# A two-layer cross-attention kernel: TensorE writes a round's value products between the two transposes of the next rows

## The edit

A step `values_taken` is new. Of the old step `values`, VectorE's part (`aT` hi and lo) goes to the new name and is called where `values` was called; TensorE's part keeps the name `values`. In the first layer the call of `values` for round 0 moves up, from behind turn 1 to between turn 0 and turn 1. Everywhere else the two calls stand together.

```diff
@@ first_round @@
             if behind:
                 do["values"](b - 1, o, 1)
+                do["values_taken"](b - 1, o, 1)
...
@@ second_round, L == 0 @@
                     do["turn"](b + 2, s, 0)
                     do["turn_low"](b + 2, s, 0)
                     do["keep"](b + 2, s)
+                do["values"](b, s, 0)
+                if turned:
                     do["turn"](b + 2, s, 1)
                 if ahead:
                     do["mask"](b + 1, o, 0, 1)
                 if turned:
                     do["turn_low"](b + 2, s, 1)
-                do["values"](b, s, 0)
+                do["values_taken"](b, s, 0)
                 if behind:
                     do["finish"](b - 1, o)
                     do["store"](b - 1, o)
...
@@ VectorE @@
-                def values(b, s, r):
+                def values_taken(b, s, r):
                     hi, lo = (t[:, RC * r:RC * (r + 1), :] for t in aT[s if L else 0])
                     result = O[:, 0:RC * R].rearrange("p (c r) -> p c r", c=RC)
                     _, n = w.use("O")
```

More of the change, by code:

```diff
@@ L259 @@
 OPS = ("weights", "weights_ready", "weights_of", "weights_ready_of", "turn", "turn_low", "query", "key", "value", "turn_query", "context",
-       "turn_context", "scores", "mask", "exp", "normalise", "probs", "values", "output", "moments", "root",
+       "turn_context", "scores", "mask", "exp", "normalise", "probs", "values", "values_taken", "output", "moments", "root",
        "norm", "affine", "residual", "projected", "finish", "load", "keep", "store", "handover", "begin_middle",
@@ L576, in all_entries @@
             do["values"](B - 1, 1, 1)
+            do["values_taken"](B - 1, 1, 1)
             do["begin_middle"]()
@@ L1123, in _ @@
                                                turn_context=turn_context, scores=scores, mask=mask,
-                                               normalise=normalise, probs=probs, values=values, output=output,
+                                               normalise=normalise, probs=probs, values_taken=values_taken, output=output,
                                                norm=norm, finish=finish, moments=moments))
```

## The program it belongs to

```python
h = jnp.concatenate([x, latents], axis=1)
q = (latents @ q_w + q_b).reshape(b, k_len, NH, DH)
kv = (h @ kv_w + kv_b).reshape(b, p + k_len, NH, DH, 2)
kmat, v = (kv[..., 0], kv[..., 1])
attn = jnp.einsum('bkhd,bnhd->bhkn', q, kmat) / DH
attn = jnp.where(full_mask[:, None, None, :], attn, -jnp.inf)
attn = jax.nn.softmax(attn.astype(jnp.float32), axis=-1).astype(q.dtype)
attn_out = jnp.einsum('bhkn,bnhd->bkhd', attn, v).reshape(b, k_len, H)
attn_out = attn_out @ out_w + out_b + residual
out = rmsnorm(attn_out, postnorm_w)
```

## Where the time went without the edit

| | us |
|---|---|
| median of three runs | 1147.17 |
| the profiled execution's own time | 1147.63 |
| its span, first to last instruction | 1145.6 |
| the first attention's entries 0 to 13, from about | 38 to 422 |
| one entry of the loop | 27.6 |

### One profiled run, no edit

One profiled execution on the slowest core, in us unless ns is written; L12 is line 12 of the kernel. 1 busy time (PEld: TensorE's weight loads), 2 busy tenths in 40 slices (PEclk: granted clock), 3 DMA queues, 4 the chain that ended last, 5 costly groups with the idle time before them and its releaser, 6 DMA issues. The chain is left out here.

```text
span 1145.6 us, 27381 instructions
## 1 busy us (share of the span) xinstructions
PE 1078.2 (94%) x8976; PEld 914.1 (80%) x8976; DVE 694.2 (61%) x2690; ACT 647.9 (57%) x2204; POOL 315.7 (28%) x493
## 2 busy tenths in 40 slices
PE   5899999999999998499999999999988999999995
PEld 4788888888888887499999999998966787787773
DVE  4577777777777776572122122112236999999995
ACT  4445555555555554473333333333427999999994
POOL 1223333333333333100000000000001455555564
PEclk9899999999999999899999999999988999999999
DMA  8211111111111110185011010010211112211200
GB/s 289 77 40 49 50 49 50 60 59 58 56 53 48 48 46 10 50 276 154 1 56 55 0 55 36 18 55 1 74 37 59 47 65 80 78 48 69 78 22 29
DMA packets 65356, 71.16 MB, mean 62 GB/s; under 512 B 7057, under 2 KB 41105, under 8 KB 65297
## 3 DMA queue, kind: packets, MB, share of 16 engines
q1 hardware_dynamic: 65296, 70.42, 19.2%
HBM read 49.43 MB, written 20.97 MB: 61 GB/s over the span
## 5 line engine op out<-in xcount | busy, mean ns | idle before, releaser
L747 POOL TENSOR_TENSOR pr<-pr,rec 128x512 f32<-128x512 f32 x128 | 130.5, 1041 | 296.2 <-DVE rec L1019 296.2
L1568 ACT ACTIVATE staged<-staged,nmax 128x128 f32<-128x128 f32 x512 | 198.2, 397 | 1.5 <-DVE nmax L1656 1.5
L2018 ACT ACTIVATE g_m<-J,b_part_m 128x256 f32<-128x256 f32 x128 | 60.5, 473 | 217.6 <-PE J L175 213.2
L852 ACT ACTIVATE pr<-pr,nmax 128x256 f32<-128x256 f32 x256 | 126.7, 501 | 3.2 <-DVE nmax L1008 3.1
L1656 DVE CUSTOM_DVE_ANT_0 staged<-S,madd 128x128 f32<-128x128 f32 x512 | 114.1, 283 | 1.8 <-issue 1.7
L1999 POOL TENSOR_TENSOR resid_m<-resid_m,b_all_m 128x512 f32<-128x512 f32 x16 | 21.8, 1385 | 321.0 <-DMA resid_m<-in_x 321.0
L1568 ACT ACTIVATION_READ_ACCUMULATOR staged<-staged,nmax 128x1 f32 x512 | 100.6, 196 | 0.0
L175 PE MATMUL J<-uplo,uphi 128*128 128x256 f32 x768 | 99.8, 286 | 0.1
L175 PE MATMUL J<-uplo 128*128 128x512 f32 x384 | 97.4, 404 | 0.0
L1008 DVE CUSTOM_DVE_ANT_0 pr<-S,madd 128x256 f32<-128x256 f32 x256 | 92.5, 418 | 7.7 <-PE S L1214 7.6
L175 PEld LDWEIGHTS J<-uplo,uphi 128*128 128x128 f32 x768 | 93.9, 191 | 3.4 <-issue 2.8
(11 more groups left out here) (242 smaller groups left out, 2835.9 us busy)
## 6 DMA issues: line engine op xcount, KB each, us to landing
kept_c<-uplo SPq DMA_DIRECT2D x32, 256.0 KB, 2.8
staged<-in_L_xattn_mlp_w SPq DMA_DIRECT2D x16, 512.0 KB, 4.8
rows<-in_ctx SPq DMA_DIRECT2D x16, 256.0 KB, 2.8
rows<-in_x SPq DMA_DIRECT2D x16, 256.0 KB, 3.0
kept_n<-n_out SPq DMA_DIRECT2D x16, 256.0 KB, 2.3
n_in<-kept_n SPq DMA_DIRECT2D x16, 256.0 KB, 3.8
resid_m<-in_x SPq DMA_DIRECT2D x16, 256.0 KB, 2.9
kept_y<-y_out_m SPq DMA_DIRECT2D x16, 256.0 KB, 2.1
```

The source lines that it names most:

```text
L747: pool.tensor_tensor(part, part, by.unsqueeze(2).broadcast_to([P, per_bank, keys]), ALU.mult).then_inc(normed, 1)
L852: last = nc.scalar.activation(part, part, ACT.Exp, bias=nmax[slot][:, at], scale=-1.0, accum_out=den[slot][:, at])
L1568: last = nc.scalar.activation(pr[k][:, i, :], pr[k][:, i, :], ACT.Exp, bias=nmax[k][:, i:i + 1], scale=-1.0, accum_out=den[r][:, at:at + 1])
L2018: nc.scalar.activation(g[slot][:, :], J[j][:, 0:PR], ACT.Gelu_apprx_tanh, bias=b1_part[:, f, :]).then_inc(J_taken[j], 1)
```

## Timing with the edit

Change in run time: -0.81%.

The changed kernel takes 1138.07 us, the median of six runs (1134.93 to 1138.84), against 1146.24 us for the kernel before (six runs, 1142.06 to 1148.09). The ratio of the runs is 0.9919, 95% interval 0.9902 to 0.9935: 9.3 us less (7.5 to 11.2). The two medians by themselves lie 8.2 us apart. The forecast was 7.7 us less.

A forecast was written before the change was run, and what follows sets the result against it. TensorE was taken to bound the loop, stopping for value 1's bank; 13 x 0.58 + 0.14 = 7.7 us less gave 1139.5 us against the runs' median, in a range of 1136.5 to 1142.6.

The forecast's parts named there:

- What bounds: Loop stage, 58 to 450 us: TensorE bounds, busy 382.97 of 392 us; its 15 waits for value 1's addition total 7.1 us.
- The price of an entry: Loop entry, turn 0 to `finish` on TensorE: 2.68 us becomes 2.10, so an entry gains 0.58 us.
- my pattern: Turn 0 to `values` on TensorE: should take what turn 1 to `values` took before, 0.59 us.
- the term of 7.5 us: Thirteen loop entries at 0.58 us each; with 0.14 us for entry 0 the forecast gain was 7.7 us.
- Restart or drain: Weight loads ahead of `values`: 0.17 us idle stays if a tiling-mode drain; if a restart, an entry gains 0.75 us.
- The rival that counted on their going: Idle ahead of `values` was a restart after the wait and goes: 9.9 us gained, 1137.3 us; chance 0.08.
- Entry 0: First loop entry: 0.44 us would be gained, but the query waits for low 1, leaving 0.14 us.
- What is late next: Behind the turns: turn 1 starts 0.52 us later, its copy still precedes low 1 by 0.35 us, VectorE does not move.
- The cover at the query: Query behind low 1 in the loop: 0.27 us left; up to 0.85 us an entry gainable before this wait ends last.
- The wait at the query: Rival: low 1 0.5 us later holds the query, 4.6 us gained, 1142.6; 0.85 later, no gain; chance 0.14.
- the late turn: Rival: turn 1 held up behind `values` waiting for `pT` copies, 9 us lost, 1156 us; chance 0.08.

## Afterwards

### Why the prediction was right

The forecast of 1139.5 us, in a range of 1136.5 to 1142.6, met 1138.07. The mechanism held; one term was too small. Of the 1.4 us between forecast and result 0.9 come from the kernel before, whose median in six runs is 1146.24 and not the 1147.17 that I started from. The gain itself was 9.3 us by the ratio, 8.2 by the medians, and not 7.7.

- *What bounds.* TensorE set the pace and the wait for value 1's bank was the only stop in the loop that the list shows. The pair of kernels with half the addition shows it: 0.27 us an entry in the old order, nothing in the new.
- *The price of an entry.* I said 0.58 us; 0.72 was measured for the change, out of 0.74 between these two profiles. Step by step: turn 0 to `values` 0.59 by my pattern, 0.53 measured; `values` to turn 1 1.01 and 1.01; turn 1 to `finish` 0.50 and 0.49. A fourth step that I left out, `finish` to `probs`, fell from 0.50 to 0.44. That brings 0.58 + 0.06 + 0.01 + 0.06 = 0.71; the mean of the last twelve entries from turn 0 to the query fell from 4.85 to 4.13, by 0.72. The other 0.02 us are scatter between profiles: from a query to the next turn 0, where the change moves nothing, it is 22.76 us before, 22.74 in this profile and again 22.76 in the second profile of the same changed kernel, where turn 0 to the query is 4.13 too. Entry 1 gained less, 0.65, since its query now waits for low 1. So the term of 7.5 us, 13 times 0.58, should have been 12 times 0.72 and 0.65, which is 9.3.
- *Why the steps are shorter.* I took patterns from places where TensorE came out of a stop or out of the narrow tiles, for steps that come out of neither. The weight loads of the changed kernel:

```profile
217.77 0.58 PEld L1151 LDWEIGHTS J<-ident,rows 128*128 128x128 f32 x4
218.52 0.81 PEld L1252 LDWEIGHTS O<-pT,V 128*32 128x32 f32 x32 [0.17 <-issue]
219.53 0.42 PEld L1151 LDWEIGHTS J<-ident,rows 128*128 128x128 f32 x4 [0.20 <-issue]
219.92 0.47 PEld L1276 LDWEIGHTS T<-ident,nrm 128*128 128x128 f32 x4
```

  Turn 0's first load starts at 217.77, 0.23 us ahead of its products at 218.00, under the product before. Turn 1's starts with its products, at 219.53, since it comes behind `values`; before, turn 1 came out of the wait and `finish` out of `values`, so both started late in this way. Now only turn 1 does. Four transposes that start late take 0.49 us to the next four, the others 0.44, also in the order with `values` ahead of turn 0. To `values`, four that start late take 0.59 and four that don't 0.53. This holds in the loop of all nine profiles; that the early load is the cause, and not something that goes with it, no run tested by itself.
- *Restart or drain.* I kept the 0.17 us of idle weight loads ahead of `values` in the sum, and they stayed, with no wait ahead of them, beside the 0.20 us on the way out. The Trainium skill, "TensorEngine Tiling (Array Packing)", section "Key Properties", says that a change of the tiling mode drains TensorE; the trace agrees, with these 0.17 and 0.20 us at the two changes. The two changes that I counted per entry are those around the moved `values`; the entry's other `values`, that of round 1, has its own. The rival that counted on their going, 9.9 us, came near the measured gain for another reason.
- *Entry 0.* I said 0.14 us, because low 1 there would hold the query. From its turn 0 to the query behind it, it was 63.55 - 59.29 = 4.26 us and is 60.81 - 56.64 = 4.17: 0.09. Low 1 does hold that query; I had counted 0.05 us from its end to the query, and it is 0.10.
- *What is late next.* ScalarE's copy of turn 1 ends at 220.83, 0.42 us ahead of low 1; I said 0.35. `n_out` starts 0.66 us sooner behind turn 0 and not 0.48, since it starts before the copy ahead of it has ended (220.72 and 220.83). The cover at the query I gave as 0.27 us for a gain of 0.58; with the larger gain 0.07 to 0.09 are left. I had said that up to 0.85 us an entry could be had before this wait; 0.72 and the 0.09 left make 0.81, less because a waiting query follows by 0.10 us and not by the 0.05 that I took. For entry 1 I had left a cover of 0.12 us at a gain of 0.58; the larger gain used it up. VectorE's idle time fell to 1.24 us; I said 1.4.
- *The rivals.* The wait at the query and the late turn did not decide here, but both are real. The first came in entries 0 and 1 at once, and in all the others when low 1 was made 0.44 us longer. The second came for turn 0 instead of turn 1, when `values` went up one step too far. What I had not listed is that `probs` waits for the banks of the masks, which is where TensorE first stopped in that order.

### What to carry to other kernels

When the bounding engine waits for a bank and work that needs nothing new stands behind the wait, put that work into the hole, and at the place that delays least what others need next: one step sooner made this kernel slower than it had been. Price the hole from start to start, not by the listed idle time, and for each new neighbour look whether its first weight load starts under the product before. Then count the cover of the next wait: here a gain of 0.72 us an entry left less than 0.1, and in two entries none.

### What the runs showed of the hardware

- Four transposes whose first weight load starts with their products take 0.49 us start to start to the next transposes; with a load 0.11 to 0.23 us ahead of the products it is 0.44. The load came late behind a stop and behind the 32-column products. The granted clock was 1.00.
- Between transposes, the weight loads stand idle 0.17 us ahead of the 32-column products and 0.20 us behind them, whether TensorE had waited before or not. Where products with 512 columns came before, it was 0.35 us on the way in the earlier trace rows.
- From the end of VectorE's write to the first weight load that waits for it, 0.07 us passed at the query (198.87 to 198.94) and 0.05 at turn 1 (225.39 to 225.44).
- A wait can be missing from TensorE's list: 0.35 us at the query in the kernel with low 1 in pieces showed, in twelve of fourteen entries, in the distances from start to start and in the weight loads' idle time alone.
